# Row sums of the diffusion matrix spread over five turns, its first square in an earlier stage, and the third recurrent pass in groups of three, three and two batches a stream

## The edit

GpSimd builds P and its transpose beside the first aggregation, for which the adjacency and its transpose are loaded ahead of the later weights. TensorE computes the first tile of P squared at the head of the first batch-norm stage; the second stage keeps three tiles, and its ScalarE work is reordered. The row sums p1 are taken in that stage, and the 16 matmuls for p2 go beside five turns (4, 3, 3, 3, 3) of the first recurrent pass. The third pass has groups of 3, 3 and 2 batches a stream instead of four groups of 2, and GpSimd's items beside it begin with two in the first turn. Every use of `CB` and `CC` becomes one of the group's own size (`sizes[i]`, `cc(i)`); those lines, allocations and semaphores are left out below.

```diff
@@ -372,10 +379,42 @@
                 pool.wait_ge(s_whi, 3)
                 nc.gpsimd.tensor_tensor(Wg0[:, 1], wgn[:, 0], as_f32(Wg0[:, 0]), ALU.subtract)
                 nc.gpsimd.tensor_tensor(Wg1[1][:], wgn[:, 1], as_f32(Wg1[0][:]), ALU.subtract)
...
+                Pdiag = rowsum_diag
+
+                def alphas():
+                    pool.wait_ge(s_sig, 2)
+                    nc.gpsimd.tensor_scalar(alpha_half[:], alpha_half[:], 0.5 * DT, None, ALU.mult).then_inc(s_P, 1)
+                    nc.gpsimd.tensor_scalar(alpha_all[:], alpha_all[:], 0.5 * DT, None, ALU.mult).then_inc(s_P, 1)
+                    pool.wait_ge(s_P, 2)
+                    nc.gpsimd.tensor_scalar(diag_col[:], alpha_half[:], -1.0, 1.0 - DT, ALU.mult, ALU.add).then_inc(s_P, 1)
+                    pool.wait_ge(s_P, 3)
+                    pool.wait_ge(s_bc, 1)
+                    for t in range(NT):
+                        nc.gpsimd.tensor_scalar(Pdiag[:, t], ident[:], diag_col[:, t:t + 1], None, ALU.mult).then_inc(s_P, 1)
+
+                def P_rows(t):
+                    if t == 0:
+                        pool.wait_ge(s_adj, 32)
+                    nc.gpsimd.tensor_scalar(Pn[:, t], adj[:, t], alpha_half[:, t:t + 1], None, ALU.mult).then_inc(s_P, 1)
+                    nc.gpsimd.tensor_tensor(PT_first[:, t], AT_raw[:, t], alpha_all[:], ALU.mult).then_inc(s_P, 1)
+
+                def P_diagonal(t):
+                    pool.wait_ge(s_P, 3 + NT + 2 * t + 2)
+                    for part in (Pn, PT_first):
+                        blk = part[:, t, t * P:(t + 1) * P]
+                        nc.gpsimd.tensor_tensor(blk, blk, Pdiag[:, t], ALU.add)
+
                 ln_split(pool, ln, 0, 1, s_agg, 1)
-                with pool.Fori(0, PAIRS - 2) as q:
+                for q in range(PAIRS - 2):
                     ln_split(pool, ln, 1, q + 1, s_agg, 2 * q + 2)
                     ln_split(pool, ln, 0, q + 2, s_agg, 2 * q + 3)
+                    if q == 0:
+                        alphas()
+                    elif q <= NT:
+                        P_rows(q - 1)
+                        if q > 1:
+                            P_diagonal(q - 2)
+                P_diagonal(NT - 1)
                 ln_split(pool, ln, 1, PAIRS - 1, s_agg, 2 * PAIRS - 2)
 
             @block.tensor
...
@@ -614,29 +651,19 @@
 
                 for b in range(B):
                     bn1(b)
+                    if b == 2:
+                        act.wait_ge(s_pow, 1)
+                        nc.scalar.activation(P2f[:, 0], bank[7][:], ACT.Copy)
 
             @block.gpsimd
             def _(pool):
                 pool.wait_ge(s_sc, 4)
-                nc.gpsimd.tensor_scalar(alpha_half[:], alpha_half[:], 0.5 * DT, None, ALU.mult).then_inc(s_P, 1)
-                nc.gpsimd.tensor_scalar(alpha_all[:], alpha_all[:], 0.5 * DT, None, ALU.mult).then_inc(s_P, 1)
-                pool.wait_ge(s_P, 2)
-                nc.gpsimd.tensor_scalar(diag_col[:], alpha_half[:], -1.0, 1.0 - DT, ALU.mult, ALU.add).then_inc(s_P, 1)
-                for t in range(NT):
-                    nc.gpsimd.tensor_scalar(Pn[:, t], adj[:, t], alpha_half[:, t:t + 1], None, ALU.mult).then_inc(s_P, 1)
-                for t in range(NT):
-                    nc.gpsimd.tensor_tensor(PTf[:, t], AT_raw[:, t], alpha_all[:], ALU.mult).then_inc(s_P, 1)
-                pool.wait_ge(s_P, 3)
-                for t in range(NT):
-                    nc.gpsimd.tensor_scalar(Pdiag[:, t], ident[:], diag_col[:, t:t + 1], None, ALU.mult).then_inc(s_P, 1)
-                for t in range(NT):
-                    pool.wait_ge(s_P, 3 + 2 * NT + t + 1)
-                    for part in (Pn, PTf):
-                        blk = part[:, t, t * P:(t + 1) * P]
-                        nc.gpsimd.tensor_tensor(blk, blk, Pdiag[:, t], ALU.add)
+                nc.gpsimd.tensor_copy(PTf[:], PT_first[:]).then_inc(s_jhi, 1)
+                pool.wait_ge(s_pow, 1)
+                pool.wait_ge(s_jhi, 1)
                 for u in range(NT):
                     nc.gpsimd.tensor_copy(AT[0][:, u], AT_raw[:, u]).then_inc(s_jhi, 1)
-                    pool.wait_ge(s_jhi, u + 1)
+                    pool.wait_ge(s_jhi, u + 2)
                     nc.gpsimd.tensor_tensor(AT[1][:, u], AT_raw[:, u], as_f32(AT[0][:, u]), ALU.subtract)
 
             @block.vector
@@ -665,6 +692,9 @@
 
             @block.tensor
             def _(pe):
+                for k in range(NT):
+                    last = nc.tensor.matmul(bank[7][:], Pn[:, k, 0:P], PT_first[:, k], start=(k == 0), stop=(k == NT - 1))
+                last.then_inc(s_pow, 1)
                 for b in range(B):
                     if b >= 4:
                         pe.wait_ge(s_o, b - 3)
...
@@ -699,20 +729,19 @@
                                              bias=bn_shift[:, C1:C1 + 1], scale=bn_scale[:, C1:C1 + 1]).then_inc(s_y, 1)
 
                 def power_out(u):
-                    act.wait_ge(s_pow, u + 1)
+                    act.wait_ge(s_pow, u)
                     nc.scalar.activation(P2f[:, u], bank[4 + u][:], ACT.Copy)
 
                 normed(0)
-                power_out(0)
-                ln_std(act, ln, 0)
                 normed(1)
                 power_out(1)
+                ln_std(act, ln, 0)
                 ln_apply(act, ln, 0, 0)
+                power_out(2)
+                normed(2)
                 ln_apply(act, ln, 1, 0)
-                normed(2)
-                power_out(2)
+                power_out(3)
                 normed(3)
-                power_out(3)
 
             @block.gpsimd
             def _(pool):
@@ -728,7 +757,8 @@
 
                 pe.sem_inc(s_t, 4)
                 for i in range(QUADS):
-                    power_tile(i)
+                    if i < NT - 1:
+                        power_tile(1 + i)
                     for s in range(4):
                         b = 4 * i + s
                         pe.wait_ge(s_y, b + 1)
@@ -757,6 +787,7 @@
                         xb = X[:, b].rearrange("p t f -> p (t f)")
                         nc.vector.tensor_tensor(xb, bank[s][:], xb, ALU.add).then_inc(s_x, 1)
 
+                nc.vector.tensor_reduce(p1[:], Pn[:], AX.X, ALU.add)
                 add(0)
                 dve.wait_ge(s_x, 4 + 2)
                 ln_first_stats(dve, ln)
...
@@ -976,9 +1007,9 @@
             def __init__(self, p, before):
                 self.p = p
                 self.W = N // p
-                self.CB = {1: 1, 2: 2, 3: 2, 4: 4}[p]
-                self.CC = self.CB * self.W
-                self.ITERS = B // self.CB // 2
+                self.sizes = {1: [1] * 8, 2: [2] * 4, 3: [3, 3, 2], 4: [4, 4]}[p]
+                assert 2 * sum(self.sizes) == B
+                self.ITERS = len(self.sizes)
                 self.GC = 3 + 4 * (p - 1)
                 self.steps = [(t, s) for t in range(p) for s in range(2)]
                 self.before = before
...
-            def view(self, buffer):
-                return buffer[:, 0:self.CC].rearrange("p (b w) -> p b w", b=self.CB)
+            def cc(self, i):
+                return self.sizes[i] * self.W
+
+            def batches(self, i, s):
+                first = 2 * sum(self.sizes[:i]) + s * self.sizes[i]
+                return first, first + self.sizes[i]
+
+            def covering(self, b):
+
+                return max(2 * i + s for i in range(self.ITERS) for s in range(2) if self.batches(i, s)[0] <= b)
+
+            def view(self, buffer, i):
+                return buffer[:, 0:self.cc(i)].rearrange("p (b w) -> p b w", b=self.sizes[i])
 
             def columns(self, h, i, t, s):
                 p = self.p
-                return h[:, bass.ds((2 * i + s) * self.CB, self.CB), t:t + (self.W - 1) * p + 1:p]
+                return h[:, slice(*self.batches(i, s)), t:t + (self.W - 1) * p + 1:p]
 
         spans = []
...
@@ -1079,10 +1118,10 @@
             def _(pool):
                 def split_x(w, i, t, s):
                     n = w.done(i, t)
-                    hi, lo = (w.view(part) for part in slot(w, i, t, s))
+                    hi, lo = (w.view(part, i) for part in slot(w, i, t, s))
                     x = w.columns(H, i, t, s)
                     if t == 0 and w.before:
-                        last = (2 * i + s + 1) * w.CB // w.before.CB - 1
+                        last = w.before.covering(w.batches(i, s)[1] - 1)
                         for stream in range(2):
                             group = last if last % 2 == stream else last - 1
                             if group >= 0:
...
@@ -1117,10 +1156,11 @@
                 def beside_p3(k):
                     if k == 0:
                         pool.wait_ge(s_Q, STEPS + 1)
-                    if k < KB:
-                        scaled(k)
-                    elif k < KB + 2 * STEPS:
-                        (sums if (k - KB) % 2 else multiples)((k - KB) // 2)
+                        scaled(0)
+                    if k + 1 < KB:
```

(76 more changed lines are left out.)

## The computation

```python
x = x + L0(h)   # A_hat @ h, W1, batch norm, relu, W2, batch norm
x = x + L1(h)   # two graph convolutions, then windows p = 1..4: an LSTM over p rows, its last h written back
x = x + L2(h)   # 8 Euler steps: h += dt * (alph * 0.5 * (adj @ h - h) + h @ w_eff - h + x0)
x = x + L3(h)   # three graph convolutions with adj * adj
```

## Baseline

| what | value |
|---|---|
| median of 3 runs | 1202.06 us (1200.21 to 1204.48) |
| the profiled execution's own time | 1198.38 us |
| its span in the profile | 1196.6 us |
| busy: TensorE (PE) | 1160.2 us, 97% |
| busy: VectorE (DVE), ScalarE (ACT), GpSimd (POOL) | 660.0, 564.7, 407.3 us |
| mean granted TensorE clock | 0.993 of full speed |

### Profiler output for the unedited kernel

The page is one execution under the profiler, slowest core; times in us unless marked ns, Lnnn a source line. Parts: engine busy times, 40 slices in busy tenths (PEclk is TensorE's granted clock), DMA queues, the critical chain, the costliest instruction groups (busy, mean ns, idle before and its releaser), DMA issues. The chain is left out here.

```text
span 1196.6 us, 16214 instructions
## 1 busy us (share of the span) xinstructions
PE 1160.2 (97%) x5486; PEld 956.6 (80%) x5486; DVE 660.0 (55%) x1527; ACT 564.7 (47%) x1064; POOL 407.3 (34%) x447
## 2 busy tenths in 40 slices
PE   8998899999999999999999999999999999999998
PEld 7873478877777998776988989888788888888886
DVE  5867567755566777767554534545433443343332
ACT  5878545547777676654322222312344244243231
POOL 4438122298658997503620222114210101010000
PEclk8999999999899999999999999999999999999999
DMA  8000000000000000001000000000000100100001
GB/s 335 0 1 0 1 1 0 0 1 1 1 1 1 1 1 1 1 1 36 1 1 1 0 0 0 0 1 31 1 1 1 36 0 0 35 0 9 27 1 36
DMA packets 11958, 16.82 MB, mean 14 GB/s; under 512 B 769, under 2 KB 9730, under 8 KB 11010
## 3 DMA queue, kind: packets, MB, share of 16 engines
q1 hardware_dynamic: 11618, 15.99, 3.8%
q10 hardware_dynamic: 288, 0.16, 0.0%
HBM read 11.95 MB, written 4.19 MB: 13 GB/s over the span
## 5 line engine op out<-in xcount | busy, mean ns | idle before, releaser
L178 POOL CAST HN_hi<-XN 128x512 fp32r<-128x512 f32 x62 | 38.3, 618 | 540.4 <-ACT XN L170 397.3
L1206 ACT ACTIVATE bank<-bank,lstm_bias 128x512 f32<-128x512 f32 (+1 forms) x180 | 108.2, 610 | 42.0 <-PE bank L58 40.7
L170 ACT ACTIVATE XN<-X,shift,rstd 128x128 f32 (+1 forms) x256 | 104.8, 483 | 7.1 <-DVE shift L162 7.0
L56 PE MATMUL bank<-lstm_x_hi,WihT_hi 128*128 128x512 f32 (+1 forms) x208 | 79.8, 384 | 3.2 <-DVE lstm_hs_lo L1257 2.0
L180 POOL TENSOR_TENSOR HN_lo<-XN,HN_hi 128x512 fp32r<-128x512 f32 x62 | 80.1, 1292 | 5.0
L57 PE MATMUL bank<-lstm_x_lo,WihT_hi 128*128 128x512 f32 (+1 forms) x208 | 77.5, 372 | 0.0
L1094 POOL TENSOR_TENSOR lstm_x_lo<-H,lstm_x_hi 128x512 fp32r<-128x512 f32 (+1 forms) x60 | 75.8, 1264 | 4.8
L58 PE MATMUL bank<-lstm_x_hi,WihT_lo 128*128 128x512 f32 (+1 forms) x208 | 77.4, 372 | 0.0
L1915 DVE SCALAR_TENSOR_TENSOR H_lo<-bank,H_hi 128x512 fp32r<-128x512 f32 x64 | 44.3, 692 | 43.0 <-ACT H_hi L1845 42.9
L1601 DVE TENSOR_TENSOR H<-bank,bias_w 128x384 f32<-128x384 f32 x64 | 35.7, 558 | 57.9 <-PE bank L58 57.9
L1484 ACT ACTIVATE Z_hi<-H 128x512 fp32r<-128x512 f32 x16 | 10.1, 632 | 113.9 <-DVE H L1601 113.9
(11 more groups left out here) (309 smaller groups left out, 3391.5 us busy)
## 6 DMA issues: line engine op xcount, KB each, us to landing
out_dram<-X SPq DMA_DIRECT2D x16, 256.0 KB, 2.3
X<-x_dram SPq DMA_DIRECT2D x3, 1024.0 KB, 10.8
H<-adj_dram SPq DMA_DIRECT2D x4, 256.0 KB, 4.4
X<-x_dram SPq DMA_DIRECT2D x2, 512.0 KB, 7.5
AT_raw<-adjT_dram SPq DMA_DIRECT2D x1, 1024.0 KB, 14.6
Wih_raw<-L_WihT_dram SPq DMA_DIRECT2D x1, 1024.0 KB, 16.6
adj<-adj_dram SPq DMA_DIRECT2D x1, 1024.0 KB, 18.6
adj<-adjT_dram SPq DMA_DIRECT2D x1, 1024.0 KB, 4.8
```

The source lines that it names most:

```text
L56: nc.tensor.matmul(out, w[0], m[0], start=first, stop=False)
L170: last = nc.scalar.activation(XN[s][:, t], X[:, bass.ds(2 * of + s, 1), t].rearrange("p a f -> p (a f)"), ACT.Relu, bias=shift[:, s, t:t + ...
L178: eng.tensor_copy(HN[s][0][:], XN[s][:]).then_inc(ln.hi_ready[s], 1)
L1206: nc.scalar.activation(out[:, 0:w.CC], bank[4 * s + g][:, 0:w.CC], ACT.Tanh if g == G_ else ACT.Sigmoid, bias=lstm_bias[:, 4 * (w.p - 1) + ...
```

## On the chip

The edit saved 0.91% of the run time.

The changed kernel takes 1191.92 us (median of 5 runs, 1188.0 to 1192.65) against 1202.06 us; the ratio is 0.9909, 95% interval 0.9887 to 0.9931. Run again beside the kernel before on another occasion it took 1189.05 us against 1202.03 us, 0.9907 (0.9887 to 0.9927). A ratio is taken over all runs of both kernels, so that it is not quite the quotient of the medians; by it the changed kernel is 11 us faster, by the medians 10 us on the first occasion and 13 on the second.

The account below looks back on a forecast made before the run. TensorE was taken to bound all three places changed. The terms 3.6 + 1.5 - 1 + 3 + 4.3 = 11.4 us gave about 1191 us, 8 times in 10 between 1184 and 1198.

Parts of the forecast that it names:

- 4.3 us forecast: Third pass: 456 matmuls of 340 columns become 228 of 510 and 114 of 340, so 75.7 us becomes 71.4.
- 3 us forecast for the clock: First recurrent pass: row-sum matmuls spread over five turns cost the same themselves, but the clock stays up, 3 us less.
- 1 us of cost for the reduction: Second batch-norm stage: VectorE's reduction for p1 moves in there and may cost 1 us.
- 3.6 us for its place: Batch norms: the first tile of P squared fills TensorE's 4.9 us wait and leaves the later stage, 3.6 us less.
- 1.5 us for the clock: Batch norms, 90 to 100 us: work in TensorE's gap should keep its clock up, about 1.5 us gained.
- The rival: Beside first layer and third pass: GpSimd's splits 1 us late in some 15 turns, near 1206 us; slower given 0.04.

Follow-up runs that it names:

- the clump put back: The changed kernel with the 16 matmuls for p2 in one clump after turn 13 again: 1192.8 us, ratio 0.9922 against the kernel before.

## Looking back

### Why the prediction was right

The kernel got 11 us faster (1202.06 to 1191.92 us, ratio 0.9909; 0.9907 on a second occasion) because three changes on TensorE's path each gave about 4 us. Alone, each measured against the kernel before: groups of 3, 3 and 2 in the third pass 0.9967, 4.0 us; spread row sums with the early reduction 0.9968, 3.9 us; the first tile of P squared in the earlier stage 0.9963, 4.4 us. Together 12.3 us, which the interval of the whole (8.3 to 13.6 us) holds. No one part is the cause. The prediction, a sum of 11.4 us to 1191 us, was right in its time and in the places of the gain. Of its steps one had the wrong mechanism, one the wrong sign, one gain is not shown and one cost was left out; that the sum came so close is partly luck, since these misses partly cancel.

- **The third pass: 4.3 us forecast; the pass lost 2.9 us and the kernel 4.0 (2.6 to 5.3), but not for the reason given.** The step that failed took counts of matmuls in windows, 0.166 us per 340-column matmul and 0.230 per wide one, as a price per matmul, so that fewer matmuls would be cheaper. Between neighbours in the timeline that wait for nothing the pace is 0.154 us for 340 columns and 0.228 for 510: nearly the same per column, and 114 fewer matmuls save 0.7 us. The window's count had waits in it: the pass of 75.5 us holds 5.3 us of holes. They stand at the head of each group, where, by the waits in the trace, turns of three gates are too short to hide the chain through ScalarE and VectorE; VectorE's split of h ended most of the waits (1.7 of 2.1 us). Wide turns hide more of it, 0.6 to 0.7 us a head instead of 1.2 to 1.7, and there are three heads instead of four; the last, narrow group's took 1.8 us. So 75.5 us became 72.6 in every profile with these groups. The Trainium skill, TensorE: Matmul & The Clock Gate, "Wait — 56ns, not 53.3ns?", has start-to-start times that grow with the columns plus about 2.5 ns, for bf16 matmuls; an estimate from it is 0.144 and 0.215 us. The trace agrees that little is paid per matmul, but measures 6 to 7% more, and the measurement decides.
- **The row sums: 3 us forecast for the clock, 1 us of cost for the reduction.** The clump of 16 matmuls does go with a lower clock: during it or within 0.8 us of its end the granted clock fell to the lower of its two levels in all five profiles that had it, and stayed at 1.00 there in the three that had not. With the reduction moved alone the kernel gained 1.4 us, with the spread as well 3.9, so the clump is worth about 2.5 us; in the traces 1.5 or 3.1, by how long the clock stayed down. The sign of the reduction's term was wrong: 2.27 us of VectorE in the recurrent stage had made TensorE wait 0.8 us, and in the batch-norm stage no cost of it is seen (24.4 us of TensorE's work before, 26.1 with it, of which 1.7 is the clock).
- **The tile: 3.6 us for its place and 1.5 us for the clock forecast; 4.4 us measured (2.8 to 6.0).** TensorE's wait of 4.9 us at the head of the first batch-norm stage is filled. The place is worth what was forecast: at full clock TensorE's matmuls of the second stage take 20.4 us instead of 24.4. What the forecast left out is on the other side: GpSimd's small steps ahead of P (4.3 us in one turn) made TensorE wait 0.6 to 1.4 us once in the aggregation, which grew by 1.7 us, from 70.0 to 71.7. The 1.5 us for the clock is not shown: in two of the four profiles with the tile the granted clock was 0.83 from 90 to 100 us as before, and the tile itself ran at the lower level; in the other two it was 1.00 there, but fell in the second stage, at 127 and 147 us.
- **The rival** was a GpSimd late by 1 us in 15 turns, with P to build beside the first layer and fewer turns in the third pass. It was late once. In the third pass it is busy 47.95 of the first 50 us after the change, and no wait of TensorE names it there.

That the first pair of profiles shows only 6.4 us, and the times 10 to 13, goes with the clock: 8.5 us of full-clock time were lost in the one profile and 12.8 in the other, and the profiled execution of the kernel before, 1198.38 us, was faster than each of its five timed runs. A second profile of the changed kernel with 8.5 us lost has a span 9.6 us shorter than the kernel before. What remains open is where the rest of the tile's 4.4 us comes from, beyond the 2.3 us that its place gives (4.0) less the longer aggregation (1.7). In the four profiles with the tile the 64 matmul records behind it take 27.6 us at a clock of 1.00, and in the four without it 29.1 to 30.7; but in two of the four the tile itself took up that gain, and in three of them the second stage lost over 2 us to the clock. ScalarE's new order in the second stage came with the tile in every run, so its share is not known either.

### What to carry to other kernels

A rate that is counted over a window holds the waits in it; before a price per instruction is taken from it, look at two neighbours in a timeline. Where the price goes by columns, wider groups are worth mainly the group heads that they save or hide. Small matmuls can cost more than their own time: here 16 matmuls of one column, 4 us in one clump, went with a fall of the clock worth 1.7 to 3.4 us in five profiles of five, and between long matmuls, over five turns, with none in three of three.

### What was unexpected

TensorE counts as busy all through the clump (4.00 of 4 us, 36 instructions, with the clump put back), and yet the granted clock was 0.57 in the next 4 us: the busy share alone did not tell of the fall. And the same kernel loses the clock at other stage edges from one execution to the next: the changed kernel's first profile had dips at 272 to 278 and 532 to 538 us, its second had neither.
